# Moving the centring of W1 and W2, one tile's scaling and half a residual, and two ways to spread a root, in a fused attention and mixture-of-experts block

## What was changed

W1 is centred (centre_w1) behind the last scores instead of behind the second Gram matrix, and its splits on ScalarE move along. GpSimd scales tile 1 of x. All loads of X are issued by SP, none by ScalarE. The first half of tile 3's residual is read out of PSUM by ScalarE and added by GpSimd. The roots of tiles 1 and 3 are split into three bfloat16 parts on GpSimd, transposed, and spread by the same products as in the third norm; those of tiles 0 and 2 stay as they were. W2 is centred behind that transpose. The last spread signals each half of its second half, and VectorE multiplies by halves. The scores of tile 3 get a bank of their own. The core of the diff:

```diff
-        ps_w1 = [pM[:, :], pB[:, HALF:N]]
+        ps_w1 = [pC[:, HALF:N], pA[:, 0:HALF]]
-        ps_st, ps_sc = pM, [pS, pB]
+        ps_st, ps_sc = [pM, pM, pM, pC], [pS, pB]
+        ps_rt2 = pA[0:3 * G2, 0:P].bitcast(BF16)
+        rb_last = [pA[:, HALF:HALF + HALF // 2], pM[:, 0:HALF // 2]]
...
             for p in range(NP):                       # SP
                 for b in range(2):
-                    sp.dma_start(X[0:C, p, b * HALF:(b + 1) * HALF], ...)
+                    for h in range(2):
+                        sp.dma_start(X[h * C:(h + 1) * C, p, b * HALF:(b + 1) * HALF], ...)
...
             evac_gram(0)                              # ScalarE
-            split_w1(0)
             evac_u(1)
-            split_w1(1)
             softmax_exp(0)
...
             evac_scores(0)
+            act.wait_ge(s["cbs"], 2)
+            act.wait_ge(s["conv"], 2 * NP - 1)
+            nc.scalar.activation(UF[:, NP - 1, 0:HALF], cv[NP - 1][0], ACT.Identity,
+                                 bias=cbs[:, B - 2:B - 1]).then_inc(s["cvb"], 1)
             evac_scores(1)
             square_means()
             evac_scores(2)
             evac_scores(3)
+            split_w1(0)
+            split_w1(1)
+            round_hi(0, 0)
+            act.wait_ge(s["rx1"], 1)
+            nc.scalar.activation(px[0], rout[:, 1, :], ACT.Exp).then_inc(s["rexp1"], 1)
+            act.wait_ge(s["rt2"], 1)
+            nc.scalar.copy(RR[:, :, :], ps_rt2.rearrange("p (k n) -> p k n", k=2)).then_inc(s["rr2"], 1)
+            round_hi(0, 1)
             act.wait_ge(s["w2p"], 1)
             for h in range(2):
                 nc.scalar.copy(w2c[:, ...], ps_w2[h]).then_inc(s["w2v"], 1)
-            round_hi(0, 0)
-            act.wait_ge(s["rx1"], 1)
-            nc.scalar.activation(px[0], rout[:, 1, :], ACT.Exp).then_inc(s["rexp1"], 1)
-            round_hi(0, 1)
...
+            pool.wait_ge(s_ut[0], 2)                  # GpSimd
+            scale1(nc.gpsimd, pool, 1)
...
-            pool.wait_ge(s["a_sb"], 1)
+            pool.wait_ge(s["cvb"], 1)
+            nc.gpsimd.tensor_tensor(T[:, NP - 1, 0:HALF], UF[:, NP - 1, 0:HALF], X[:, NP - 1, 0:HALF],
+                                    ALU.add).then_inc(s["t3"], 1)
+            pool.wait_ge(s["pow2"], 1)
+            split3(nc.gpsimd, link, 0, 2, r2[:, 1:NP:2, :], s["s2"])
             low_w1(0)
             low_w1(1)
             low(0, 0)
...
-            scale1(1)                                 # VectorE
...
-            residual1(3)
+            residual1(3, (1,))
...
-            scale_z(NP - 1, 1)
+            for i in range(2):
+                dve.wait_ge(s["rb3"], 2 * NP + i)
+                cols = slice(HALF + i * HALF // 2, HALF + (i + 1) * HALF // 2)
+                nc.vector.tensor_tensor(V[:, NP - 1, cols], ZS[:, NP - 1, cols], rb_last[i], ALU.mult).then_inc(s["vv"], 1)
...
+            def turn2():                              # TensorE
+                pe.wait_ge(s["s2"], 1)
+                pe.wait_ge(s["w1f"], 2)
+                for i in range(2):
+                    last = turn(ps_rt2[:, i * P:(i + 1) * P], i)
+                last.then_inc(s["rt2"], 1)
...
+                if p % 2:                             # in spread2
+                    spread(rb[p][b], b * CH // 2, CH // 2, p // 2).then_inc(s["rb"], 1)
+                    return
...
             gram(1)
-            centre_w1()
             att_p1(0)
...
-            scores(1)
             turn_t(2, 0)
+            scores(1)
+            turn_t(2, 1)
             squares(1)
-            turn_t(2, 1)
+            turn_t(3, 0)
             turn_scores(0)
-            turn_t(3, 0)
+            turn_t(3, 1)
             turn_scores(1)
-            turn_t(3, 1)
             scores(2)
-            centre_w2(0)
+            scores(3)
             turn_scores(2)
-            scores(3)
-            centre_w2(1)
             turn_scores(3)
+            centre_w1()
             bias_logits()
             spread2(0, 0)
+            spread2(0, 1)
             logits()
-            spread2(0, 1)
+            turn2()
+            for i in range(2):
+                centre_w2(i)
+            for b in range(2):
+                spread2(1, b)
             for b in range(2):
                 spread2(2, b)
-            for b in range(2):
-                spread2(1, b)
```

More of the change, by code:

```diff
@@ L206, in build_program @@
         ps_b1, ps_mt, ps_cb = ps_p1, ps_vb, [q[:, 388:392] for q in small_bank]
-        ps_w1 = [pM[:, :], pB[:, HALF:N]]
+        ps_w1 = [pC[:, HALF:N], pA[:, 0:HALF]]
         ps_w2 = [pC[:, 0:HALF // 2], pC[:, HALF:HALF + HALF // 2]]
-        ps_st, ps_sc = pM, [pS, pB]
+        ps_st, ps_sc = [pM, pM, pM, pC], [pS, pB]
+        ps_rt2 = pA[0:3 * G2, 0:P].bitcast(BF16)
         ps_rt3 = [pS[0:3 * G2, 0:P // 2].bitcast(BF16)] * (NP - 1)
-        rb3 = [[pS[:, :], pS[:, :]]] * (NP - 2) + [[pS[:, :], pB[:, HALF:N]], [pA[:, 0:HALF], pA[:, HALF:N]]]
+        rb3 = [[pS[:, :], pS[:, :]]] * (NP - 2) + [[pS[:, :], pB[:, HALF:N]], [pA[:, 0:HALF]]]
+        rb_last = [pA[:, HALF:HALF + HALF // 2], pM[:, 0:HALF // 2]]
         ps_last = [pM[:, 0:P], pB[:, 0:P]]
@@ L227, in build_program @@
         names = ("ones wz iota onesm brz wrz wrd w1f wcp wcv bvz bvd gram gs tb u p1 p1s s_ps sms exs a_sb b1 b1s mt mts "
-                 "cbs conv t mh gc sq2 sqz msq st sr w1p w1h w1l w2p w2v pow1 tt bt sc red2 pow2 rb hi lo lg rexp1 rexp2 "
-                 "ssw half_tanh rx1 rx2 rx3 wkd top w1g "
+                 "cbs conv t mh gc cvb t3 sq2 sqz msq st sr w1p w1h w1l w2p w2v pow1 tt bt sc red2 pow2 rb hi lo lg rexp1 rexp2 "
+                 "s2 rt2 rr2 ssw half_tanh rx1 rx2 rx3 wkd top w1g "
                  "g2 b1d c2d mm1 gelu mm2 zs sq3 row3 rw3 mom3 red3 pow3 s3 rt3 rr3 rb3 vv tbeta dve pool").split()
@@ L248, in add_residual, with scale1 @@
             engine.tensor_tensor(OUT[:, p, cols], V[:, p, cols], T[:, p, cols], ALU.add).then_inc(s_fin[2 * p + h], 1)
+        def scale1(engine, queue, p):
+            queue.wait_ge(s["pow1"], p // 2 + 1)
+            for j0 in (0, CH // 2):
+                j1 = j0 + CH // 2
+                engine.tensor_tensor(
+                    UT[:, p, j0:j1, 1:P + 1].rearrange("p j (b c) -> p j b c", b=2),
+                    XT[:, p, j0 * P:j1 * P].rearrange("p (j b c) -> p j b c", b=2, c=C),
+                    rt1[:, p, 2 * j0:2 * j1].rearrange("p (j b) -> p j b", b=2).unsqueeze(3)
+                    .broadcast_to([P, CH // 2, 2, C]), ALU.mult).then_inc(s_ut[p], 1)
         @block.sync
@@ L259, in _ @@
                 for b in range(2):
-                    sp.dma_start(X[0:C, p, b * HALF:(b + 1) * HALF],
-                                 x_cha[b * C:(b + 1) * C, p, 0:HALF]).then_inc(s_x[p], 16)
+                    for h in range(2):
+                        sp.dma_start(X[h * C:(h + 1) * C, p, b * HALF:(b + 1) * HALF],
+                                     x_cha[b * C:(b + 1) * C, p, h * HALF:(h + 1) * HALF]).then_inc(s_x[p], 16)
             for b in range(2):
@@ L296, in _ @@
             act.dma_start(cstb[:, :], constb).then_inc(s_cstb, 16)
-            for p in range(NP):
-                for b in range(2):
-                    act.dma_start(X[C:P, p, b * HALF:(b + 1) * HALF],
-                                  x_cha[b * C:(b + 1) * C, p, HALF:N]).then_inc(s_x[p], 16)
             def evac_gram(g):
@@ L336, in evac_scores @@
                     act.wait_ge(s["sc"], p - 1)
-                nc.scalar.copy(SR[:, p % 2, :], ps_st[:, 0:2 * P]).then_inc(s["sr"], 1)
+                nc.scalar.copy(SR[:, p % 2, :], ps_st[p][:, 0:2 * P]).then_inc(s["sr"], 1)
             def square_means():
@@ L573, in _ @@
                 pool.wait_ge(s["wrz"], 2 * h + 2)
+            pool.wait_ge(s_ut[0], 2)
+            pool.wait_ge(s_xh[1][0], 16)
+            pool.wait_ge(s_xh[1][1], 16)
+            scale1(nc.gpsimd, pool, 1)
             pool.wait_ge(s_wsm, 16)
@@ L576, in _ @@
                                   w("br").unsqueeze(1).broadcast_to([P, B, E])).then_inc(s["brz"], 1)
-            pool.wait_ge(s["a_sb"], 1)
+            pool.wait_ge(s["cvb"], 1)
+            pool.wait_ge(s_x[NP - 1], 64)
+            nc.gpsimd.tensor_tensor(T[:, NP - 1, 0:HALF], UF[:, NP - 1, 0:HALF], X[:, NP - 1, 0:HALF],
+                                    ALU.add).then_inc(s["t3"], 1)
+            pool.wait_ge(s["pow2"], 1)
+            split3(nc.gpsimd, link, 0, 2, r2[:, 1:NP:2, :], s["s2"])
             low_w1(0)
@@ L663, in rstd1 @@
                 rsqrt(v1[:, cols], n * G2, rt1[:, p:p + n, :].rearrange("p n k -> p (n k)"), s["pow1"], between, p * G2)
[L665 to L674, removed]
             def att_p1(g):
@@ L764, in _ @@
             rstd1(0, 2)
-            scale1(0)
-            scale1(1)
+            scale1(nc.vector, dve, 0)
             for p in range(2, NP):
@@ L771, in _ @@
             rstd1(2, 2)
-            scale1(2)
+            scale1(nc.vector, dve, 2)
             att_p1(0)
```

(69 more changed lines are left out.)

## What the kernel has to compute

```python
# a norm over channels, channel attention, residual
u   = (x - mean_c(x)) / sqrt(var_c(x) + 1e-6)
qkv = Wqkv @ u + bqkv                     # 8 heads of 8 channels
att = softmax(q @ k.T * scale)            # 8 x 8 for each head, over all positions
x   = x + Wout @ (att @ v) + bout
# tokens: norm, router, two experts, norm, residual
t   = tokens(x)
z   = layernorm(t)                        # the second norm
rw  = softmax(mean_tokens(z) @ Wr + br)   # scaled by the expected loads, softmax again
top_w, top_i = top_k(rw, 2); top_w = softmax(top_w)     # two experts for each image
y   = sum_k top_w[k] * (gelu(z @ W1[top_i[k]] + b1) @ W2[top_i[k]] + b2)
t   = t + layernorm(y + z) * gamma + beta # the third norm
```

## Baseline

| | before |
|---|---|
| time, median of 3 runs | 97.44 us (97.40 to 97.64) |
| profiled execution: time, span | 97.48 us, 95.7 us |
| TensorE products busy | 83.5 us, 87% |
| VectorE busy | 63.5 us, 66% |
| ScalarE busy | 50.8 us, 53% |
| GpSimd busy | 34.6 us, 36% |
| chain that ended last, by engine | TensorE 43%, GpSimd 17%, DMA 10%, VectorE 8%, ScalarE 7% |

### Profiler output for the unedited kernel

The page is one execution under the profiler, slowest core; times in us unless marked ns, Lnnn a source line. Parts: engine busy times, 40 slices in busy tenths (PEclk is TensorE's granted clock), DMA queues, the critical chain, the costliest instruction groups (busy, mean ns, idle before and its releaser), DMA issues.

```text
span 95.7 us, 2267 instructions
## 1 busy us (share of the span) xinstructions
PE 83.5 (87%) x765; PEld 45.0 (47%) x765; DVE 63.5 (66%) x223; ACT 50.8 (53%) x90; POOL 34.6 (36%) x83
## 2 busy tenths in 40 slices
PE   4993999999799999969749999999989999998800
PEld 1343696899664256649613327323333332335400
DVE  0089999992649799897998886326354464659350
ACT  0000474755487412406636999995997779643000
POOL 6000000003600000005434499949272660499900
PEclk9999999999999999999999999999999999999995
DMA  2899999950000000001430015686000026018654
GB/s 48 259 405 293 301 262 295 334 110 0 0 0 7 0 0 0 3 7 31 106 82 0 10 36 137 160 191 145 0 0 0 0 70 149 7 25 194 191 138 110
DMA packets 6554, 9.82 MB, mean 103 GB/s; under 512 B 1040, under 2 KB 3344, under 8 KB 6544
## 3 DMA queue, kind: packets, MB, share of 16 engines
q1 hardware_dynamic: 4688, 6.51, 26.2%
q10 hardware_dynamic: 1856, 3.18, 11.1%
HBM read 5.49 MB, written 2.10 MB: 79 GB/s over the span
## 4 chain that ended last, share of the span: by engine, by line
PE 43%; POOL 17%; DMA 10%; DVE 8%; ACT 7%; issue 6%; POOLq 4%; ACTq 1%; SPq 1%; DVEq 0%
DMA cst<-consts_dram 7%; POOL LO L518 7%; PE pB L970 4%; PE pS L970 4%; PE pA L980 4%; PE pC L1269 4%; POOL r L559 4%; ACT H L444 3%; POOLq L529 3%; POOL XT L248 3%; PE pA L1043 2%; PE pM L1057 2%; DMA ST<-LO 2%; PE pC L1031 2%; PE pS L1031 2%
## 5 line engine op out<-in xcount | busy, mean ns | idle before, releaser
L1269 PE MATMUL pC<-H,w2g 128*64 128x512 f32 x64 | 15.9, 603 | 0.0
L518 POOL TENSOR_TENSOR LO<-UF,HI 128x512 f16<-128x512 f32 x8 | 9.1, 1158 | 18.7 <-ACT HI L354 18.7
L652 DVE BATCH_NORM_STATS2 bst<-XT 128x6 f32<-128x128 f32 x32 | 6.5, 281 | 5.1 <-DMA XT<-x_tok_dram 5.1
L1161 PE MATMUL pM<-wz 128*128 128x512 bf16 x25 | 7.3, 456 | 1.3 <-POOL wz L511 1.3
L444 ACT ACTIVATE H<-pA,b1s 128x1024 f32<-128x1024 f32 x6 | 6.7, 1113 | 2.4 <-PE pA L1245 2.4
L534 POOL COPY w1g<-w1hl 128x256 f16 x14 | 5.2, 409 | 7.1 <-issue 5.0
L524 POOL TENSOR_TENSOR w1hl<-SQ,w1hl 128x512 f16<-128x512 f32 x2 | 2.3, 1159 | 15.0 <-DVE A L699 15.0
L361 ACT ACT_TABLE_LOAD x1 | 1.3, 1283 | 10.8 <-issue 10.8
L444 ACT ACTIVATE H<-pB,b1s 128x1024 f32<-128x1024 f32 x6 | 6.8, 1126 | 0.0
L354 ACT CAST HI<-UF 128x512 f16<-128x512 f32 x8 | 4.7, 617 | 3.3 <-DVE UF L758 3.3
L1269 PEld LDWEIGHTS pC<-H,w2g 128*64 128x64 f32 x64 | 3.9, 136 | 5.0 <-issue 4.0
(11 more groups left out here) (235 smaller groups left out, 190.8 us busy)
## 6 DMA issues: line engine op xcount, KB each, us to landing
out_dram<-XT SPq DMA_DIRECT2D x12, 128.0 KB, 2.4
XT<-x_tok_dram SPq DMA_DIRECT2D x2, 512.0 KB, 9.4
X<-x_cha_dram SPq DMA_DIRECT2D x8, 128.0 KB, 11.7
X<-x_cha_dram ACTq DMA_DIRECT2D x8, 128.0 KB, 11.5
ST<-HI SPq DMA_DIRECT2D x6, 128.0 KB, 2.4
ST<-LO SPq DMA_DIRECT2D x6, 128.0 KB, 2.4
XT<-x_tok_dram SPq DMA_DIRECT2D x2, 256.0 KB, 4.8
XT<-x_tok_dram ACTq DMA_DIRECT2D x2, 256.0 KB, 5.0
```

Source lines behind the costliest of these rows:

```text
L518: nc.gpsimd.tensor_tensor(LO[:, p, cols], UF[:, p, cols], HI[:, p, cols], ALU.subtract).then_inc(s["lo"], 1)
L652: return nc.vector.bn_stats(bst[:, p, j, :], XT[:, p, j * P:(j + 1) * P].rearrange("p (b c) -> p c b", b=2))
L1161: mm(pM[:, :], wz[:, 0:P], wz[:, :], start=True, stop=True)
L1269: last = mm(half(y_ps[:, b * HALF:(b + 1) * HALF], h), w2g[:, p % 2, b, k, :], H[:, step % 2, i, h * HALF:(h + 1) * HALF], start=False, st ...
```

## A guess before measuring

Up to 41 us TensorE's in-order stream and, from 38 us, VectorE's root bound it, then one thread through HI, LO and ST; 0.55 + 0.2 + 0.3 = 1.05 us, 97.44 to 96.4 us, range 95.7 to 97.2.

## On the chip

The kernel now needs 1.3% less time.

The changed kernel takes 96.58 us against 97.82 us (medians of 20 executions each); the ratio is 0.9869, 95% interval 0.9841 to 0.9897, which is 1.3 us. A second comparison gave 96.43 against 97.84 us, ratio 0.9853 (0.9792 to 0.9915).

A forecast was written before the change was run, and what follows sets the result against it.

The forecast's parts named there:

- W1's centring off the early stage: Gram stage: 1.04 us of centring leaves the chain, the next product starts near 16.17 instead of 16.75; 0.55 us come through.
- GpSimd's scaling: Gram stage: scaling tile 1 takes GpSimd 1.16 us, ending near 14 us, before the Gram matrix wants its second half.
- 0.2 us for the second norm's root: Tile 3's half residual (0.74 us) leaves VectorE, which then waits for transposes, so 0.2 us is counted, not 0.74.
- W1's late splits and low parts just fit in front of LO: Between scores and LO: GpSimd finishes the low parts near 42.9 us, against LO's start at 43.65; that just fits.
- The 0.75 us of the prediction: At LO: the early gain said to survive, since W1's low parts end in time.
- W2's centring was put inside the 0.2 us of the root: Before the second norm's root: W2's centring leaves TensorE, counted with the moved half residual as 0.2 us together.
- The rival that the prediction gave: Before LO: W1's splits 1.5 us late hold GpSimd to 44.4 us, LO 0.75 us later, 97.9 us; slower 0.12.
- Nothing for the bfloat16 spreads of tiles 1 and 3: Spreads of the roots: bf16 shortens TensorE where GpSimd binds, so it is given nothing.
- 0.3 us in the tail: Last pass: starts behind half of the 1.12 us spread, in two parts of some 0.38 us instead of 0.70; 0.3 us.

## Looking back

### Why the prediction was right, and where its sum was not

The kernel is 1.3 us faster (96.58 us beside 97.82) where 1.05 us were forecast (96.4 us, range 95.7 to 97.2). The main cause: before the second norm's root two engines, TensorE with W1's centring and VectorE with the scaling of tile 1, were each in the way of the third Gram product, and the change cleared both; that is 0.74 of the 1.30 us that the rows show up to the last addition. It was kept because W2's centring moved out of the way as well: with that alone put back the end was 0.95 us later.

- **W1's centring off the early stage, said to be worth 0.55 us.** The stage gained 0.74 us, and the cause was named by half. The product behind the Gram matrix did start 0.53 us earlier, as forecast (3.29 against 3.82 us behind the transposes of tile 0), but this alone brings nothing. With W1 late but tile 1 still scaled on VectorE the third Gram product started 5.61 us behind those transposes, and in the kernel before 5.62, as TensorE then stood 0.56 us for VectorE's scaling of tile 2. With W1 early and the scaling on GpSimd it was 5.41, with both moved 4.88. The step that failed is that the 0.55 us "come through" by W1's move: the prediction asked of GpSimd's scaling only whether it came too late, and not what the 1.3 us that it frees on VectorE were for. That the stage gained no less than the forecast is owed to the scaling, which the prediction priced at nothing.
- **0.2 us for the second norm's root.** Measured 0.29 us between the third Gram product and the root. With the half residual back on VectorE 0.22 of it were lost, the end was 0.30 us later. Counting what TensorE's transposes leave, and not the 0.74 us taken from VectorE, was right. The other 0.07 us weren't tested; the new order of the transposes and the statistics is a candidate.
- **W1's late splits and low parts just fit in front of LO.** They did, with nothing to spare: HI was ready at 43.15 us, GpSimd's low parts ended at 43.22 and LO began at 43.23. From the root to LO it took 3.72 us, 3.70 before and 3.71 with W1 early, so the whole early gain, 1.01 us, got past LO. The 0.75 us of the prediction was the sum of its two early terms, both sized too small (0.55 and 0.2 for 0.74 and 0.29).
- **W2's centring was put inside the 0.2 us of the root.** That is the wrong place for it. With W2 early again the root did not move (26.04 us behind the transposes of tile 0, in both kernels), but W1's work came later by 1.14 us, LO started 1.08 us later and the end was 0.95 us later. The rival that the prediction gave, W1's splits too late for LO, is what W2's move prevents.
- **Nothing for the bfloat16 spreads of tiles 1 and 3.** Right: with float32 spreads the last addition was at 77.38 us behind the transposes of tile 0 against 77.42, and the ratio to the kernel before 0.9850 (0.9827 to 0.9873).
- **0.3 us in the tail.** Right: 0.34 us between the last root and the last addition; with the last pass whole again the end was 0.35 us later.
- **What the sum left out.** Of the 1.01 us at the second expert product 0.76 were left at the first activation of the experts' third step. The sums on VectorE that weigh b2 by the routing (c2) had become the last to arrive: the product with b2 took 1.09 us during a GpSimd pass, and 0.30 us in the kernel before. In the changed kernel, and in those with W1 early, with float32 spreads or with W2 early, the third step starts 2.36 us behind c2, before the change 2.64. Taking those operands through PSUM brought c2 0.95 us forward, yet the end by 0.05 only, because GpSimd's LO passes and W1 gathering came next in the chain. The 0.2 us that came back behind the third step were a wait in the kernel before: there the third tile's first expert product stood for GpSimd's gathering of its W1, while in the changed kernel TensorE's own list and that gathering end together. This product starts 0.97 us earlier, and from it to the last root it takes 21.0 us in every kernel run here. Its chain before, and then in the changed kernel:

```profile
64.51 0.41 POOL w1g L534
...
64.96 0.84 PE pA L1245 x6
```

```profile
63.56 1.01 PE pC L1308 x4
...
64.58 0.84 PE pA L1284 x6
```

The parts are not additive: put back one by one, W1 (0.47), tile 1's scaling (0.73), the residual (0.30), W2 (0.95) and the tail (0.35) cost 2.8 us together, more than twice what the change brought. W1's move pays only while the scaling and W2 keep its path clear.

### What to carry to other kernels

Where two engines reach a product at nearly the same time, moving work off the earlier one shows nothing and off the later one only the difference (here 0.01 and 0.21 us of 0.74), and an undo of one move seems to cost most of it; look at both waits, and move from both. Work that is moved off an early path needs a free slot on every engine that it passes through later (here TensorE, ScalarE and GpSimd in turn), and what occupies that slot has to move first. When small VectorE sums stand beside long GpSimd passes, one operand in PSUM can keep them short.

### What the runs showed of the hardware

A VectorE product of 128x64 with both operands in SBUF took 1.09 us beside a GpSimd pass of 1.14 us, and 0.22 us with one operand in PSUM beside the same pass. In the kernel before it took 0.30 us with both operands in SBUF, beside the end of a GpSimd copy of W1 (to 55.55 us) and only the first 0.1 us of such a pass (from 55.52 us); what other GpSimd work costs it wasn't tested. The lines of the changed kernel, VectorE and then GpSimd, and VectorE's of the kernel before:

```profile
54.64 1.09 DVE L896 TENSOR_TENSOR hb<-hb,b2c 128x64 f32<-128x64 f32 x1
...
54.49 2.28 POOL L534 TENSOR_TENSOR LO<-UF,HI 128x512 f16<-128x512 f32 x2
```

```profile
55.32 0.30 DVE L883 TENSOR_TENSOR hb<-hb,b2c 128x64 f32<-128x64 f32 x1
```

GpSimd's first of these two passes ends near 55.63 us (half of 2.28), VectorE's product at 55.73, 0.1 us behind it. The Trainium skill, "SBUF — State Buffer", section "Who interferes with whom", says that a VectorE instruction with two SBUF inputs contends with a GpSimd instruction that reads SBUF, and that one with at most one such input, outside the two-port modes, does not; the rows agree, 1.09 against 0.22 us.

Staging transfers of 64 KB were bound by SP's issuing, 0.6 us each, eight in a row; with two of them issued by ScalarE the second expert product started 1.04 us earlier and the first 0.37 us later.

In the profile taken with the result, the granted clock was 0.55 between 44.4 and 47.8 us, near the lower of its two levels (1.2 of 2.4 GHz), and tile 2's spread of 32 products took 3.38 us there; in the second profile it took 1.97 us at a granted clock of 1.00. TensorE had stood 0.56 us for ScalarE's copy of W2 just before, in both profiles, so this wait alone does not decide it; what does stays open. The line of the profile taken with the result, and then that of the second:

```profile
44.42 3.38 PE L1154 MATMUL pC<-cst,r 128*64 128x128 f32 x32 [0.56 <-ACT w2c L419]
```

```profile
44.85 1.97 PE L1154 MATMUL pC<-cst,r 128*64 128x128 f32 x32 [0.57 <-ACT w2c L419]
```
